# An adaptive-norm transformer block: the loop of the attention written out, its lower queries taken first, and part of the expert layer moved under the attention

**Trace summary.** One profiled execution on the slowest core, in us unless ns is written; L12 is line 12 of the kernel. 1 busy time (PEld: TensorE's weight loads), 2 busy tenths in 40 slices (PEclk: granted clock), 3 DMA queues, 4 the chain that ended last, 5 costly groups with the idle time before them and its releaser, 6 DMA issues.

```text
span 356.4 us, 7191 instructions
## 1 busy us (share of the span) xinstructions
PE 285.0 (80%) x2238; PEld 118.2 (33%) x2238; DVE 259.7 (73%) x453; ACT 195.6 (55%) x407; POOL 115.9 (33%) x210
## 2 busy tenths in 40 slices
PE   2874555798889988988998988988988788969692
PEld 2763430222322332332332232232233243525340
DVE  4688579878688778877877877877861242695776
ACT  1043420067667857866767766767877754524320
POOL 5194529281510420330420330340150132062441
PEclk9997865679999999999999999999999989989899
DMA  7125584000200110110110110020000000010102
GB/s 217 43 89 178 179 289 151 3 1 3 70 24 3 46 46 3 45 47 1 44 46 1 44 46 1 28 61 1 0 1 2 0 2 0 3 29 0 30 2 60
DMA packets 20794, 16.42 MB, mean 46 GB/s; under 512 B 2554, under 2 KB 20644, under 8 KB 20772
## 3 DMA queue, kind: packets, MB, share of 16 engines
q1 hardware_dynamic: 20624, 15.76, 14.4%
q10 hardware_dynamic: 148, 0.39, 0.3%
HBM read 8.61 MB, written 7.34 MB: 45 GB/s over the span
## 4 chain that ended last, share of the span: by engine, by line
PE 55%; DVE 22%; ACT 11%; issue 6%; DMA 2%; POOL 1%; ACTq 1%; SPq 0%; DVEq 0%; POOLq 0%
PE pv L513 19%; PE st L497 10%; ACT prob L734 9%; DVE pmax L926 8%; PE ring L460 8%; PE ring L467 4%; DVE xh L847 3%; PE st L582 3%; PE ring L582 2%; PE ring L523 2%; DVE stats L818 1%; ACT uo L741 1%; PE ring L540 1%; DVE rot_b L872 1%; DVE x L1047 1%
## 5 line engine op out<-in xcount | busy, mean ns | idle before, releaser
L926 DVE TENSOR_REDUCE pmax<-ring 128x2 f32<-128x1024 f32 (+2 forms) x144 | 170.3, 1221 | 30.5 <-PE ring L460 29.6
L734 ACT ACTIVATE prob<-st 128x512 f32<-128x512 f32 x288 | 152.7, 601 | 70.5 <-PE st L497 70.3
L513 PE MATMUL pv<-prob,vg 128*32 128x512 f32 (+3 forms) x768 | 80.5, 508 | 5.8 <-ACT uo L741 5.8
L497 PE MATMUL st<-qs,ks 51*128 51x512 bf16 (+3 forms) x384 | 73.7, 330 | 14.0 <-ACT prob L734 13.7
L1169 POOL TENSOR_SCALAR_AFFINE_SELECT prob<-prob 128x512 f32<-128x512 f32 x64 | 39.5, 634 | 127.1 <-ACT prob L734 126.7
L460 PE MATMUL ring<-ks,qs 48*128 48x128 bf16 (+2 forms) x640 | 59.5, 276 | 13.2 <-DVE pmax L926 12.8
L460 PEld LDWEIGHTS ring<-ks,qs 48*128 48x128 bf16 x640 | 22.2, 97 | 73.3 <-issue 49.7
L497 PEld LDWEIGHTS st<-qs,ks 51*128 51x128 bf16 x384 | 22.4, 95 | 43.6 <-ACT prob L734 36.5
L513 PEld LDWEIGHTS pv<-prob,vg 128*32 128x32 f32 x768 | 17.3, 110 | 28.8 <-issue 28.1
L467 PE MATMUL ring<-causal_bf,ident_bf 128*128 128x512 bf16 x64 | 21.4, 420 | 5.7 <-DMA ks<-parts_dram 4.0
L1081 POOL TENSOR_TENSOR rstd<-var_eps,mhalf 128x4 f32<-128x4 f32 x8 | 8.2, 1030 | 42.9 <-DVE var_eps L823 42.8
(11 more groups left out here) (120 smaller groups left out, 288.5 us busy)
## 6 DMA issues: line engine op xcount, KB each, us to landing
parts_dram<-parts SPq DMA_DIRECT2D x8, 384.0 KB, 3.1
qs<-parts_dram SPq DMA_DIRECT2D x32, 96.0 KB, 2.2
ks<-parts_dram SPq DMA_DIRECT2D x32, 96.0 KB, 2.2
parts_dram<-parts SPq DMA_DIRECT2D x8, 256.0 KB, 3.0
x_sb<-in_L_attn_x SPq DMA_DIRECT2D x4, 256.0 KB, 3.7
parts_dram<-parts SPq DMA_DIRECT2D x8, 128.0 KB, 2.4
out_x<-x SPq DMA_DIRECT2D x4, 256.0 KB, 2.3
wffn<-in_L_ffn_W SPq DMA_DIRECT2D x1, 512.0 KB
```

Source lines behind the costliest of these rows:

```text
L497: last = pe.matmul(st[:, n % SB, col:col + CHUNK - off], ks[par][r:r + KROWS, j // CT, s // 2, P * (j % CT):P * (j % CT) + P], qs[par][r:r ...
L513: last = pe.matmul(pv[VW * s:VW * s + VW, off:CHUNK], vg[par][:, j, s, :], prob[:, f % PB, col:col + CHUNK - off], start=(j == 0), stop=(b ...
L734: nc.scalar.activation(prob[:, n % PB, :], st[:, n % SB, :], ACT.Exp, scale=SCALE).then_inc(p_ready, 1)
L926: nc.vector.tensor_reduce(dst, src, AX_X, ALU.max).then_inc(s_free, 1)
```

**Old kernel.**

| what | value |
|---|---|
| median, lowest, highest | 361.04, 355.48, 361.6 us |
| the profiled execution: its time | 358.07 us |
| its span in the trace | 356.4 us |
| TensorE matmul busy | 285.0 us (80%) |
| VectorE busy | 259.7 us (73%) |
| ScalarE busy | 195.6 us (55%) |
| GpSimd busy | 115.9 us (33%) |
| first score fill, last weighted sum of the attention | 71.2 us, 299.6 us |
| mean granted clock of TensorE | 0.941 |

**Task.**

```python
h = _layernorm(x) * (1 + ca) + sa          # sa, ca, ga, sb, cb, gb: from silu(c) @ wmod, one set per batch
q, k, v = heads(h @ Wq), heads(h @ Wk), heads(h @ Wv)
q, k = _apply_rope(q), _apply_rope(k)
scores = where(causal, q @ k.T / dk ** 0.5, -inf)
x = x + ga * (softmax(scores) @ v).merge() @ Wo
h = _layernorm(x) * (1 + cb) + sb
idx = argmax(h @ sign(tile_sigs).T, axis=-1)   # 8 experts
x = x + gb * (h @ W[idx] + b[idx])
```

**Change tried.** The program is written out without loops. Every use of the ring of PSUM banks stands in one list (`ORDER`), and a fill waits for the one that had its bank before. The lower queries (`LO`) are taken before the upper (`HI`). Group 0's stacks are made on the chip by three matmuls with a selection matrix each (`first_stack`), not by way of DRAM. Projections give q and k transposed, with a second, pair-swapped copy of the weights, so that the rotation is two products and a sum and no transposes of q and k follow. Five lower units of group 0 stand ahead of its lower maxima, and chunks 2 and 3 of the front stand between units. The attention's output, second norm and routing of chunks 0 and 1 (`heads` to `bias`) lie under groups 4 and 5, their experts (`y`) under group 7, and `heads` and `wo` of chunk 2 near the end of group 7. Both norms are now applied by ScalarE (scale and shift), with two further small GpSimd operations for the shift. The weighted sums of whole upper blocks are cut in two column halves. Ten 128x128 identity matmuls stand ahead of TensorE's first work.

```diff
+WARM = 10
 ...
+    lo = [[(LO, 0, 256, 512)], [(LO, 0, 0, 256)], [(LO, 1, 128, 512)], [(LO, 3, 384, 512), (LO, 2, 256, 512)]]
+    hi = [[(HI, j, a, a + 256)] for j in range(4) for a in (0, 256)]
+    hi += [[(HI, 4, 256, 512)], [(HI, 4, 0, 256)], [(HI, 5, 128, 512)], [(HI, 7, 384, 512), (HI, 6, 256, 512)]]
+    return lo, hi
 ...
+PV_AT = {4: 0, 5: 1, 6: 2, 7: 3, 9: 4, 10: 5, 11: 6, 12: 7, 13: 8, 14: 9, 15: 10, 16: 11, 17: 12}
+PV_NEXT = {0: 13, 1: 14, 2: 15}
 ...
+BEFORE = [("small",), ("mod",), ("x", 0), ("q", 0), ("x", 1), ("k", 0), ("v", 0), ("q", 1), ("gates",), ("k", 1), ("v", 1)]
+BEFORE += [("sel", LO, pair, ten) for pair in range(2) for ten in range(2)]
+BEFORE += [("unit", 0, n) for n in range(NLO)]
+BEFORE += [("sel", HI, pair, ten) for pair in range(2) for ten in range(2)]
+BEFORE += [("x", 2), ("unit", 0, 5), ("unit", 0, 6), ("q", 2), ("k", 2), ("mx", 0, LO), ("unit", 0, 7), ("v", 2), ("unit", 0, 8),
+           ("x", 3), ("unit", 0, 9), ("unit", 0, 10)]
+GAP = [("unit", 0, 16), ("unit", 0, 17), ("q", 3), ("k", 3), ("unit", 1, 0), ("v", 3), ("unit", 1, 1), ("mx", 0, HI), ("unit", 1, 2),
+       ("sums", 0, LO), ("unit", 1, 3), ("unit", 1, 4)]
+GAP_PV = {("unit", 0, 16): 0, ("unit", 0, 17): 1, ("q", 3): 2, ("unit", 1, 0): 3}
+STAGES = ("heads", "wo", "xt", "scores", "choice", "bias")
+STAGES_AT = {(4, 2): ("heads", 0), (4, 4): ("wo", 0), (4, 11): ("xt", 0), (4, 12): ("scores", 0), (4, 14): ("choice", 0), (4, 16): ("bias", 0),
+             (5, 2): ("heads", 1), (5, 4): ("wo", 1), (5, 11): ("xt", 1), (5, 12): ("scores", 1), (5, 14): ("choice", 1), (5, 16): ("bias", 1),
+             (7, 12): ("heads", 2), (7, 13): ("wo", 2),
+             (7, 2): ("y", 0, 0), (7, 3): ("y", 0, 1), (7, 6): ("y", 0, 2), (7, 7): ("y", 0, 3),
+             (7, 8): ("y", 1, 0), (7, 9): ("y", 1, 1), (7, 14): ("y", 1, 2), (7, 15): ("y", 1, 3)}
+AFTER = [("xt", 2), ("scores", 2), ("choice", 2), ("bias", 2), ("sums", LAST, HI), ("y", 2, 0), ("heads", 3), ("wo", 3), ("y", 2, 1), ("y", 2, 2), ("y", 2, 3),
+         ("xt", 3), ("scores", 3), ("y", 3, 2), ("choice", 3), ("y", 3, 3), ("bias", 3), ("y", 3, 0), ("y", 3, 1)]
 ...
+def units_at(u, b):
+    if u == 0:
+        return [(0, 11 + b)] if b <= 4 else [(1, b)] + ([(2, b - 16)] if b >= 16 else [])
+    units = [(u + 1, n) for n in (range(b + 2, b + 3) if b <= 14 else range(17, 18) if b == 15 else ())] if u < LAST else []
+    return units + ([(u + 2, b - 16)] if b >= 16 and u < LAST - 1 else [])
+def ring_at(u, b):
+    order = [("mx", u, HI)] if b == 1 and u else []
+    order += [("sums", u - 1, HI)] if b == 5 and u else []
+    order += [("mx", u + 1, LO)] if b == 7 and u < LAST else []
+    order += [("sums", u, LO)] if b == 10 and u else []
+    order += [STAGES_AT[u, b]] if (u, b) in STAGES_AT else []
+    return order + [("unit", *what) for what in units_at(u, b)]
 ...
+ORDER = list(BEFORE)
+for _u in range(GROUPS):
+    for _b in range(BEATS):
+        ORDER += ring_at(_u, _b) + (GAP if (_u, _b) == (0, 4) else [])
+ORDER += AFTER
 ...
-            for c in range(2):
-                store_parts(c)
-            for c in range(2):
-                sp.wait_ge(parts_out[1 - c], 16 * 6)
-            sp.wait_ge(const_done, 2)
-            for par in range(2):
-                load_stacks(0, par, 1)
 ...
-            load_maxima(0, 0, 1)
-            for c in range(2, 4):
-                sp.wait_ge(parts_out[c], 16 * 6)
 ...
-            group(0, 0, True, True)
-            with sp.Fori(0, 2) as it:
-                group(it, 1, True, True)
-                group(it + 1, 0, True, True)
 ...
+            store_parts(0)
+            sp.wait_ge(const_done, 4)
+            load_stacks(1, LO)
+            load_maxima(0, LO)
+            store_parts(1)
+            load_stacks(1, HI)
+            load_maxima(0, HI)
+            store_parts(2)
+            load_maxima(1, LO)
+            load_stacks(2, LO)
+            for u in range(1, GROUPS):
 ...
+            def first_stack(hl, pair, ten):
+                m = ("sel", hl, pair, ten)
+                claim(m)
+                pe.wait_ge(part3, 2 * hl + ten + 1)
+                pe.wait_ge(sel_ready, 6)
+                for part in range(3):
+                    last = pe.matmul(first_bank(m), sel[:, ten, part, pair, :], parts[0:GH * DK, hl, ten, part, :], start=part == 0, stop=part == 2)
+                last.then_inc(filled, 1)
 ...
+                    for m in ring_at(u, b):
+                        member(m)
+                    score_fill(u, 2 * b)
+                    score_fill(u, 2 * b + 1)
+                    if b in PV_NEXT and u:
+                        weighted_sums(u - 1, PV_NEXT[b])
+                    if b in PV_AT and (u or b > 7):
+                        weighted_sums(u, PV_AT[b])
+                    if u == 0 and b == 4:
+                        for m in GAP:
+                            member(m)
+                            if m in GAP_PV:
+                                weighted_sums(u, GAP_PV[m])
+            for b, m in zip((NB - 3, NB - 2, NB - 1), AFTER[0:3]):
+                weighted_sums(LAST, b)
+                member(m)
+            for m in AFTER[3:]:
+                member(m)
 ...
-            group(0, 0, True, True)
-            with pe.Fori(0, 3) as it:
-                group(it, 1, False, True)
-                group(it + 1, 0, False, True)
-            group(3, 1, False, False)
-            for b in (NB - 2, NB - 1):
-                weighted_sums(3, 1, b)
-            experts(0, 0, 1)
 ...
+                pe.wait_ge(const_done, 1)
+                for _ in range(WARM):
+                    pe.matmul(ring[:, 0, 0:P], ident[:], ident[:], start=True, stop=True)
+                pe.wait_ge(small_in, 32)
 ...
+                cols = slice(CHUNK * (c % 2), CHUNK * (c % 2) + CHUNK)
+                nc.vector.tensor_tensor(mcos[:, ten, :], bank(BANKS[m][0]), rope_sb[:, 0, cols], ALU.mult)
+                nc.vector.tensor_tensor(msin[:, ten, :], bank(BANKS[m][1]), rope_sb[:, 1, cols], ALU.mult).then_inc(dve_took, 1)
+            def add_turned(c, ten):
+                dve.wait_ge(*taken((("q", c), ("k", c))[ten]))
+                nc.vector.tensor_tensor(roped[:, ten, :], mcos[:, ten, :], msin[:, ten, :], ALU.add).then_inc(added, 1)
```

More of the change, by code:

```diff
@@ L36 @@
 NEG = -1.0e30
+LO, HI = 0, 1
 def max_units():
[L47 to L55, removed]
+    lo = [("diag", 0), ("diag", 2), ("wide", 2, 0), ("wide", 3, 1), ("two", 1, 0, 3, 0)]
+    hi = [("full", i, pr) for i in range(4, 8) for pr in (0, 1)]
+    hi += [("diag", 4), ("diag", 6), ("wide", 6, 4), ("wide", 7, 5), ("two", 5, 4, 7, 4)]
+    return lo, hi
@@ L58, in score_fills @@
+LO_UNITS, HI_UNITS = max_units()
+UNITS = LO_UNITS + HI_UNITS
+NU, NLO = len(UNITS), len(LO_UNITS)
 def score_fills():
-    fills, blocks = [], []
-    for c in (1, 0):
+    fills, at = [], {}
+    for c in (LO, HI):
         for j in range(CT * c + 1):
-            blocks.append([(c, j, [(len(fills) + s, 0) for s in range(GH)])])
-            fills += [[(c, j, s, 0)] for s in range(GH)]
+            for s in range(GH):
+                at[c, j, s] = (len(fills), 0)
+                fills.append([(c, j, s, 0)])
@@ L76 @@
[L76 to L89, removed]
@@ L92 @@
-BEATS = NF // 2
[L93 to L109, removed]
@@ L112, in ring_count @@
[L112 to L134, removed]
+        for s in range(GH):
+            at[c, j + 1, s], at[c, j + 3, s] = (len(fills), 0), (len(fills), 3 * P)
+            fills.append([(c, j + 1, s, 0), (c, j + 3, s, 3 * P)])
@@ new lines, with masks_before @@
+LO_BLOCKS, HI_BLOCKS = weighted_blocks()
+BLOCKS = LO_BLOCKS + HI_BLOCKS
+NB, NBLO = len(BLOCKS), len(LO_BLOCKS)
+LAST_FILL = [max(FILL_AT[c, j, s][0] for c, j, _, _ in block for s in range(GH)) for block in BLOCKS]
+MASKS = [(LO, 0), (LO, 1), (LO, 3), (LO, 2), (HI, 4), (HI, 5), (HI, 7), (HI, 6)]
+NM = len(MASKS)
+assert NF % SB == 0 and NF % PB == 0
+def masks_before(b):
+    need = [MASKS.index((c, j)) for c, j, a, _ in BLOCKS[b] if (c, j) in MASKS and a == max(0, P * j - CHUNK * c)]
+    return max(need) + 1 if need else 0
@@ new lines @@
+BANKS = {m: (2 * (i % 2), 2 * (i % 2) + 1) for i, m in enumerate(RING)}
+BANKS.update(OWN_BANKS)
+ACT_KINDS = ("x", "v", "mx", "gates", "heads", "xt", "choice")
+Y_ACT = ((2, 0), (2, 1), (3, 2), (3, 3))
+Y_DVE = ((0, 0), (0, 1), (0, 2), (0, 3), (1, 0), (1, 1), (1, 2), (1, 3), (2, 2), (2, 3), (3, 0), (3, 1))
+SEL_DVE = (("sel", LO, 0, 1),)
+ACT_TAKES = [m for m in ORDER if m[0] in ACT_KINDS or (m[0] == "sel" and m not in SEL_DVE) or (m[0] == "y" and m[1:] in Y_ACT)]
+DVE_TAKES = [m for m in ORDER if m not in ACT_TAKES]
@@ L137, in rope_tables, with last_user @@
+assert len(set(ORDER)) == len(ORDER) and all(("unit", u, n) in BANKS for u in range(GROUPS) for n in range(NU))
+assert all(("sums", u, c) in BANKS for u in range(GROUPS) for c in range(2))
+def last_user(member, bank):
+    before = [m for m in ORDER[:ORDER.index(member)] if bank in BANKS[m]]
```

(260 more changed lines are left out.)

1097 lines of the change are left out of this document (474 added, 623 removed).

**Outcome.** The kernel now needs 5.4% more time.

The changed kernel is slower: 377.56 us (median of 4, 375.22 to 379.34) against 360.88 us, a ratio of 1.0539, 95% interval 1.0367 to 1.0712. The ratio is taken from fast executions alone, and for the kernel before these are two of four (355.48 and 360.71 us). By the medians the change costs 16.7 us, 4.6%. The forecast was 315 us. The profiled execution took 376.41 us, with a span of 374.7 us.

A forecast was written before the change was run, and what follows sets the result against it. Groups were taken as limited by TensorE (busy 30.8 of 35 us), then VectorE (27.4). Spans: 356.4 - 28 (tail) - 11 (front) + 5 (added work), about 322; less some 1 us a group, about 315 us, range 300 to 332.

The forecast's parts named there:

- Chunks 0 and 1 leave the tail: VectorE and GpSimd have room under groups 4, 5 and 7: After the attention: work of chunks 0 and 1 moves under groups with room on VectorE and GpSimd, part of 28 us saved.
- keep their work: Groups between the first and last: work and order of limits stay the same, so their time was counted as unchanged.
- 2 us for steps of GpSimd and ScalarE: Added cost of about 2 us for GpSimd's longer power step and second norms on ScalarE.
- Add 3 us to group 7 for the expert matmuls, less the units that it never had.: Group 7: 3 us added for 32 expert matmuls in two halves each, less the units that it never had.
- The tail: 28 us go.: After the attention: some 58 us shrink to a chain for chunk 3 estimated at 30 us, with chunk 2 beside it.
- Group 0 ends near 88 us, not 99: 11 us go.: Front: no DRAM trip and only five of 18 units ahead of the first fills, so group 0 ends 11 us earlier.
- Written-out code spares 1 us a group.: All groups: code without loops spares the loop's waits, some 1 us a group.
- The way to the other side: TensorE waits for upper maxima, 6 us in each of seven groups; time stays about 357 us; no chance of its own given.

**Why the prediction was wrong.**

**The main cause.** The change did not only move the experts, it also gave them the PSUM banks in larger pieces. A pair of tiles took all four banks of the ring, and VectorE freed none of them before the 15th of its 16 steps, so filling and reading took turns, and the attention's score fills waited behind them in TensorE's order. With all work kept in its place, and only the banks handed over in halves (four experts of two tiles), the kernel took 359.05 us instead of 377.56. These 18.5 us are more than the whole loss of 16.7 us. With the experts behind the attention the same edit brought 372.93 down to 362.15 us. In the chain of the changed kernel's group 7 three reads by VectorE of 3.72 us stand between fills; with halves none does. The two profiled executions are 12.5 us apart, of which 7.7 us lie in groups 6 and 7 and 4.1 us in the tail. The granted clock of whole executions was 0.88 to 0.91 with whole tiles and 0.90 to 0.93 with halves; how much of the 18.5 us is the clock's was not separated. The Trainium skill, page "PSUM — Partial Sum Buffer", section "Summary: rules for kernel authors", says that who reads PSUM while a matmul runs should have the matmul go to a different bank. The traces show what keeping to it costs when a reader's piece leaves no other bank: the two engines took turns (3.71 us of fills, 3.72 us of reads); with two banks left they did not.

The hold on the banks does not make up the whole distance to the forecast. Without it the kernel is still 44 us above the 315 us that were predicted. Of the 60 us between the forecast's span and the measured one, some 31 lie in groups 4 to 7, 19 up to the end of group 0, and 10 in the tail.

**"Chunks 0 and 1 leave the tail: VectorE and GpSimd have room under groups 4, 5 and 7", and the groups "keep their work".** This is the step that failed. Room on VectorE was there (it was busy 8.5 us in group 7 before), but it was not what counted. Work under the attention needs TensorE and a place in the ring as well, and for these the prediction put nothing in groups 4 and 5; it had 2 us for steps of GpSimd and ScalarE. TensorE was busy 24.7 of 27.4 us in a plain group. With the moved steps groups 4 and 5 took 15.2 us more than before. With these steps put behind group 6, and the experts behind the attention, the two groups fell from 71.5 to 54.3 us. TensorE's busy time had grown by 10.8 us there (31.3 and 29.0 against twice 24.7), at a granted clock of 0.91 and 0.95 where a plain group has 1.00; the rest of the growth is time in which TensorE did nothing.

**"Add 3 us to group 7 for the expert matmuls, less the units that it never had."** This term was mis-sized. Groups 6 and 7 took 16.9 us more than before (72.2 for 55.3; two of the eight tiles were filled before group 6 ended), and TensorE's busy time in them grew by 13.3 us. Eight tiles at 1.9 us are 15 us of TensorE alone; a few steps that had stood under group 7 left it. The prediction counted 32 matmuls, where the program has 16 there (two banks for each tile), but put them at too little: the tail of the kernel before shows the matmuls of one tile's size, two banks, at 1.72 us (start, us, what).

```profile
340.41 1.72 PE ring L582 x4
```

Nor was there anything to take off for missing units, since group 7 had none in the kernel before either. The hold on the banks came on top. With two of eight expert steps kept on VectorE and all matmuls in place, groups 6 and 7 took 62.1 us, of which TensorE was busy 57.0; so even without the hold they are 7 us longer than before.

**"The tail: 28 us go."** The mechanism was right, the size was not: 18.4 us went. The tail kept a chain of 38.2 us, where 30 had been estimated; with banks in halves it was 34.2 us.

**"Group 0 ends near 88 us, not 99: 11 us go."** By the copies group 0 had ended at 103.5 us. The first fills came 15 us earlier (56 for 71 us), but group 0 ended 7.2 us later, since from its first fill to its end it took 55 us, not 32. The prediction counted VectorE's work in the front, which did shrink (75.6 us for 86.6 in the first 112 us), and left out TensorE's, which grew (90.2 for 78.9). New there are the matmuls with the pair-swapped weights (9.5 us busy), the selection matmuls (8.9) and the identity matmuls (4.5); transposes of q and k (5.1) are gone. From 20 to 112 us the mean granted clock was 0.74 against 0.83. Without the ten identity matmuls the end of group 0 stayed (111.4 us), so they are not the reason. What each of the other parts costs in time was not tried and stays open.

**"Written-out code spares 1 us a group."** Groups 1 to 3 took 0.9 us less each, so the size held there. No run took back the loop alone, so that the writing-out is the reason is not shown.

**The way to the other side** was named as a single list of PSUM uses in which TensorE waits, and put at 357 us. The list was the right place to look, but not the maxima: in groups 4 and 5 TensorE waited 2.7 us for them in all, not 6 us in each group. The waits that counted, 7.2 us under groups 6 and 7, came with the experts.

**What the move itself is worth.** With banks in halves the kernel took 359.05 us with chunk 0's and 1's steps and experts under the attention, and 362.15 us with the experts and most of these steps behind it: some 3 us in favour of the move. What the tail gives is paid for almost in full by longer groups.

**What to carry to other kernels.**

Before work is moved under another stage, ask for each thing that it uses whether that stage has it to spare: the engine with the idle time, but also the engine that limits the stage, and the buffers through which they meet. Where buffers are taken in one fixed order, the piece in which they are handed over must leave the producer something to fill while the consumer reads; here a piece that took all of them turned two engines that overlap into two that alternate. When a large rewrite comes out slower, change one property at a time: here the place of the experts and the way the banks are handed over were varied each for itself, and only then did the two costs come apart.

**What was not expected of the hardware.**

TensorE's clock fell where its work thinned out. In a run whose expert matmuls under group 7 filled only 64 of 512 columns, the granted clock was 0.54 between 284 and 315 us, so mostly the lower of its two levels (1.2 of 2.4 GHz); the changed kernel, which differs in these matmuls alone, had 0.94 there. TensorE's busy time in this stretch did not fall with the work: 24.3 us, and 22.4 with full matmuls. So less work for TensorE gave back only part of its time: 7.9 us of the kernel's time went, where 11 had been expected if TensorE's time were the cost. The Trainium skill, page "TensorE: Matmul & The Clock Gate", section "What's actually happening", says that the low rate is the default and that activity releases it; the trace agrees, for what had changed where the clock stayed low was that TensorE had less to do.

Work put in to keep the clock up did so for a moment only. With ten identity matmuls ahead, TensorE's next four transposes took 0.66 us, without them 1.11; the projection after these took 2.08 us either way, and the kernel 377.56 and 380.84 us.

The clock also made equal programs unequal. Group 7 is the same code with and without the ten identity matmuls, and TensorE's waits for VectorE there are the same 7.2 us; yet in the two profiled executions it took 42.0 us at a granted clock of 0.96 and 48.7 us at 0.81.
